# Two pairs of score banks, one bank for all else, and the value embedding added by an accumulating transfer

## What was changed

The score banks become two pairs, each of two banks. VectorE takes the maxima of two S units with one reduction of 1024 columns. An S pair waits until the reduction two pairs back is done.

`m0`, `m1` and `m2` become one bank `m`. All other products of a batch use it one after the other, in an order laid out by `between` on TensorE, each waiting for the reader of the one before. The relative logits are read by VectorE straight from the bank, without a copy on ScalarE.

`near_minus_max`, `finish_attention` and the second half of the row maximum (`c_parts[1]`, `c_used`) move from VectorE to GpSimd. The near arrays are laid out as heads by offsets (h, j) in place of (j, h).

`add_emb_v`, four GpSimd additions per batch, goes. `v_near` is first filled with the embedding rows by one transfer, and then the windows of the V rows are added to it by an accumulating transfer that GpSimd issues. GpSimd fills `vaug` with one instruction in place of four.

The transfers of a batch and the first projections are in another order: the parts of Q and K are saved and packed before the K and V rows.

```diff
-        s_bank = [... psum_tensor(f"s_bank{i}", [P, T], fp32) for i in range(2)]
+        s_pair = [... psum_tensor(f"s_pair{i}", [P, 2, T], fp32) for i in range(2)]
-        m0, m1, m2 = ... [P, T] each
+        m = ctx.enter_context(nc.psum_tensor("m", [P, T], fp32))
...
             def load_v_near(b):
                 wait(sp, S["near_v_ready"], line(b, TB))
-                sp.dma_start(v_near[:, :, :], windows(v_rows, b)).then_inc(S["v_near_in"], 16)
+                rows = ev_rows[:, :].rearrange("p (o c) -> p o c", o=1).to_broadcast([P, TB, J * E])
+                sp.dma_start(v_near[:, :, :], rows).then_inc(S["v_near_filled"], 16)
...
             def s_unit(b, q, u):
-                    four = (0, 1) < (q, u) < (2, 2)
-                    wait(pe, S["max_ready"], done - 3 if four else done - 1)
+                if u % 2 == 0:
+                    wait(pe, S["max_ready"], PAIRS * (QUADS * b + q) + u // 2 - 1)
                 g, n = u // TB, u % TB
-                bank = max_bank(q, u)
+                bank = s_pair[u // 2 % 2][:, u % 2, :]
...
+            def between(b, q, u, last):
+                    if (q, u) == (0, 1):
+                        transposes_xn(b + 1)
+                    if (q, u) == (0, 3):
+                        pe.wait_ge(S["xnT_ready"], b + 2)
+                        project_T(m, 0)
+                    if (q, u) == (0, 7):
+                        pe.wait_ge(S["qkT_ready"], 2 * (b + 1) + 1)
+                        project_T(m, 1)
+                    if (q, u) in ((0, 12), (0, 14), (1, 0)):
+                        n = ((0, 12), (0, 14), (1, 0)).index((q, u)) + 1
+                        pe.wait_ge(S["nat_ready"], TB * (b + 1) + n)
+                        project(m, n)
...
+                        elif q == 2 and not last:
+                            pe.wait_ge(S["near_ready"], 2 * (b + 1) + 1)
...
+                        transpose_o(b, q - 1)
...
-            def add_emb_v(b):
-                pool.wait_ge(S["v_near_in"], 16 * (b + 1))
-                for n in range(TB):
...
-                    own.did(pool.tensor_tensor(v4, v4, e4, ALU.add))
+            def add_v_windows(b):
+                pool.wait_ge(S["kv_saved"], 32 * (b + 1))
+                pool.wait_ge(S["v_near_filled"], 16 * (b + 1))
...
+                pool.dma_start(v_near[:, :, :], windows, accum_op=ALU.add).then_inc(S["v_near_in"], 16)
...
-            def max_unit(b, q, u):
-                dve.tensor_reduce(neg_max[:, q % 2, u // TB, u % TB:u % TB + 1], max_bank(q, u)[:, :], AX.X, ALU.max, negate=True)\
+            def max_pair(b, q, k):
+                dve.tensor_reduce(neg_limits[:, q, g, n:n + 2, 0], s_pair[k % 2][:, :, :], AX.X, ALU.max, negate=True)\
                     .then_inc(S["max_ready"], 1)
...
-            def row_maximum(b, q, step):       # four small instructions on VectorE
+            def row_maximum(b, q):             # two on VectorE, then second_part on GpSimd
+                dve.tensor_reduce(neg_c[:, :, :].rearrange("p g n -> p (g n)"), limits, AX.X, ALU.min)\
+                    .then_inc(S["row_max_ready"], 1)
+                dve.tensor_reduce(c_parts[:, 0, :, :].rearrange("p g n -> p (g n)"), limits, AX.X, ALU.min)\
+                    .then_inc(S["row_max_ready"], 1)
```

More of the change, by code:

```diff
@@ L354, in _ @@
             pack(zero, 0, 0)
-            load_k_near_half(zero, 1)
-            for q in (1, 2):
-                pack(zero, q, 0)
+            save_kv(zero)
+            pack(zero, 1, 0)
+            wait(sp, S["pads_written"], 64)
+            load_k_near(zero)
+            pack(zero, 2, 0)
             save_xnT(zero)
+            wait(sp, S["ev_rows_ready"], 1)
             load_v_near(zero)
@@ L363, in body @@
                 nxt = after(b)
+                pack(b, 3, line(b, units))
                 if not first:
                     load_v_near(b)
-                pack(b, 3, line(b, units))
                 if not last:
                     save_xnT(nxt)
+                    save_parts(nxt)
+                    pack(nxt, 0, line(b, units, UNITS))
                     save_kv(nxt)
                     load_k_near(nxt)
-                    save_parts(nxt)
-                    for q in range(QUADS - 1):
+                    for q in (1, 2):
                         pack(nxt, q, line(b, units, UNITS * (q + 1)))
@@ L414, in project, with project_T, relative @@
                     .then_inc(S["nat_ps"], 1)
-            def project_T(b, n):
-                pe.wait_ge(S["nat_ready"], TB * b + 3 + n)
-                pe.matmul((m1, m2)[n][:, :], wcat[:, n * E:(n + 1) * E], xnT[:, :], start=True, stop=True)\
+            def project_T(bank, n):
+                pe.matmul(bank[:, :], wcat[:, n * E:(n + 1) * E], xnT[:, :], start=True, stop=True)\
                     .then_inc(S["qkT_ps"], 1)
[L422 to L433, removed]
+            def relative(bank, k):
+                for n in (2 * k, 2 * k + 1):
+                    at_edge = n in (0, TB - 1)
+                    cols = bank[:, (n - 2 * k) * JH:(n - 2 * k + 1) * JH]
+                    ins = pe.matmul(cols, qT[:, n * P:(n + 1) * P], ek_block[:, :, :].rearrange("p h j -> p (h j)"),
+                                    start=True, stop=not at_edge)
+                    if at_edge:
+                        ins = pe.matmul(cols.rearrange("p (h j) -> p h j", j=J), ident[:, :],
+                                        edge[:, n // (TB - 1), :].rearrange("p (j h) -> p h j", h=H), start=False, stop=True)
                 ins.then_inc(S["rel_ps"], 1)
@@ L492, in transpose_o @@
                 pe.wait_ge(S["pvT_ready"], QUADS * b + q + 1)
[L494 to L497, removed]
                 for n in range(TB):
-                    ins = pe.transpose(m0[:, n * P:(n + 1) * P], pvT[:, n * P:(n + 1) * P], ident[:, :])
+                    ins = pe.transpose(m[:, n * P:(n + 1) * P], pvT[:, n * P:(n + 1) * P], ident[:, :])
                 ins.then_inc(S["o_ps"], 1)
@@ L527, in _ @@
             pe.wait_ge(S["scaled"], 2)
+            pe.wait_ge(S["xnT_ready"], 1)
+            for n in range(2):
+                project_T(st_bank[n], n)
             pe.wait_ge(S["bias_ready"], 1)
             for n in range(TB):
-                project(0, n)
-            for n in range(2):
-                project_T(0, n)
+                project((m, s_pair[1][:, 0, :], s_pair[1][:, 1, :], s_pair[0][:, 0, :])[n], n)
             pe.wait_ge(S["block_ready"], 1)
-            for n in range(TB):
-                relative(0, n)
+            pe.wait_ge(S["qkT_ready"], 2)
+            pe.wait_ge(S["nat_ready"], TB)
+            for k in range(2):
+                relative((m, st_bank[1])[k], k)
             pe.wait_ge(S["masks_ready"], 2)
@@ L539, in _ @@
                     s_unit(0, q, u)
-                    if q == 1 and u == 1:
+                    if q == 1 and u == 3:
+                        pe.wait_ge(S["near_ready"], 2)
                         transpose_c(0, 0)
+            def between(b, q, u, last):
+                first = isinstance(b, int) and b == 0
+                cT_before = QUADS * b + q + 1
+                o_before = QUADS * b + q - 1
+                if not last:
+                    if (q, u) == (0, 1):
+                        pe.wait_ge(S["cT_ready"], cT_before)
+                        if not first:
+                            pe.wait_ge(S["x_res_ready"], b - 1)
+                        transposes_xn(b + 1)
[4 more added lines that the diff above has]
+                        pe.wait_ge(S["qkT_ready"], 2 * (b + 1) + 1)
+                        wait(pe, S["o_raw_ready"], QUADS * b)
+                        project_T(m, 1)
+                    if (q, u) == (0, 10):
+                        pe.wait_ge(S["cT_ready"], cT_before + 1)
+                        project(m, 0)
+                    if (q, u) in ((0, 12), (0, 14), (1, 0)):
+                        n = ((0, 12), (0, 14), (1, 0)).index((q, u)) + 1
+                        pe.wait_ge(S["nat_ready"], TB * (b + 1) + n)
+                        project(m, n)
+                    if (q, u) == (2, 3):
+                        if isinstance(b, int) and b == B - 2:
+                            pe.wait_ge(S["route_kept"], 1)
+                        else:
+                            pe.wait_ge(S["cT_ready"], cT_before)
+                        relative(m, 0)
+                    if (q, u) == (2, 9):
+                        pe.wait_ge(S["cT_ready"], cT_before + 1)
+                        relative(m, 1)
+                if u == 5:
+                    if q == 0 and not first:
+                        if last:
+                            pe.wait_ge(S["cT_ready"], cT_before)
+                            pe.wait_ge(S["x_res_ready"], b - 1)
+                        else:
+                            pe.wait_ge(S["qkT_ready"], 2 * (b + 1) + 1)
+                        transpose_o(b - 1, QUADS - 1)
+                    if q > 0:
+                        if q == 1 and not last:
```

(149 more changed lines are left out.)

363 lines of the change are left out of this document (135 added, 228 removed).

## The computation

```python
xn = layernorm(x)
q, k, v = heads(xn @ Wq + bq) * D**-0.5, heads(xn @ Wk + bk), heads(xn @ Wv + bv)   # D = 8
p = softmax(q @ k.T + to_absolute(q @ emb_rel_k.T))          # 9 near columns per row
att = (p @ v + to_relative(p) @ emb_rel_v) @ Wo + bo
route = top2_masked(softmax(xn @ w_gate + b)) / sum_over_batches * 8
ids = top_k(route, 256)                                      # per expert and batch
ffn = scatter_add(gelu(xn[ids] @ W1 + b1) @ W2 + b2)
out = x + att + ffn
```

## Baseline

| | us |
|---|---|
| median of 3 runs | 754.84 (753.87 to 755.05) |
| span of the profiled execution, first to last instruction | 750.6 |
| busy: TensorE / VectorE / ScalarE / GpSimd | 613.2 / 616.1 / 391.0 / 475.9 |
| share of the span | 82% / 82% / 52% / 63% |
| mean granted TensorE clock, as a share of full speed | 0.941 |

### One profiled run, no edit

One profiled execution on the slowest core, in us unless ns is written; L12 is line 12 of the kernel. 1 busy time (PEld: TensorE's weight loads), 2 busy tenths in 40 slices (PEclk: granted clock), 3 DMA queues, 4 the chain that ended last, 5 costly groups with the idle time before them and its releaser, 6 DMA issues. The chain is left out here.

```text
span 750.6 us, 13424 instructions
## 1 busy us (share of the span) xinstructions
PE 613.2 (82%) x3892; PEld 263.4 (35%) x3892; DVE 616.1 (82%) x1110; ACT 391.0 (52%) x754; POOL 475.9 (63%) x446
## 2 busy tenths in 40 slices
PE   0435778998899889988999899989997977798697
PEld 0211233333433343434333433343333322232366
DVE  6639889979798889887997899799978999989511
ACT  1200455666467646763676467646764544466221
POOL 6244566959676967695869687868785786309000
PEclk9957799999999999998999999999998998999799
DMA  5445151146114601461135203520352013001011
GB/s 167 133 127 169 50 198 48 48 156 216 35 48 164 220 32 45 163 216 41 36 144 206 79 33 119 216 96 33 120 211 102 33 38 153 29 30 44 14 57 56
DMA packets 38516, 77.44 MB, mean 103 GB/s; under 512 B 3347, under 2 KB 22419, under 8 KB 38486
## 3 DMA queue, kind: packets, MB, share of 16 engines
q1 hardware_dynamic: 37110, 75.84, 28.8%
q10 hardware_dynamic: 1376, 1.23, 0.6%
HBM read 61.79 MB, written 14.75 MB: 102 GB/s over the span
## 5 line engine op out<-in xcount | busy, mean ns | idle before, releaser
L702 ACT ACTIVATE PT<-st_bank 128x512 f32<-128x512 f32 x512 | 295.8, 598 | 185.3 <-PE st_bank L474 175.2
L988 DVE TENSOR_REDUCE neg_max<-s_bank 128x1 f32<-128x512 f32 x384 | 256.6, 680 | 80.5 <-PE s_bank L461 80.1
L459 PE MATMUL s_bank<-K,Q 128*128 128x512 bf16 x384 | 153.7, 401 | 79.7 <-DVE neg_max L988 59.0
L472 PE MATMUL st_bank<-Q,K 128*128 128x512 bf16 x512 | 198.6, 389 | 4.5 <-ACT PT L702 3.8
L486 PE MATMUL pv_bank<-PT,vaug 128*9 128x512 f32 x1024 | 138.2, 613 | 1.1 <-ACT PT L702 0.9
L834 POOL TENSOR_TENSOR qk_prod<-k_near,nat 128x1152 f32<-128x1152 f32 x32 | 86.6, 2707 | 65.8 <-DVE near_qk L968 59.5
L459 PEld LDWEIGHTS s_bank<-K,Q 128*128 128x128 bf16 x384 | 37.7, 98 | 240.6 <-DVE neg_max L988 169.2
L474 PE MATMUL st_bank<-band_b,ident_b 128*128 128x136 bf16 (+1 forms) x512 | 115.1, 225 | 0.0
L874 POOL TENSOR_TENSOR v_near<-v_near,rest_data 128x1152 f32<-128x1152 f32 x32 | 78.8, 2495 | 49.6 <-DMA v_near<-v_rows 49.6
L859 POOL TENSOR_TENSOR pv_prod<-v_near,near_p 128x1152 f32<-128x1152 f32 x32 | 70.1, 2192 | 50.3 <-ACT near_p L729 47.9
L461 PE MATMUL s_bank<-band_b,ident_b 128*128 128x132 bf16 (+1 forms) x384 | 87.8, 229 | 0.0
(11 more groups left out here) (166 smaller groups left out, 869.0 us busy)
## 6 DMA issues: line engine op xcount, KB each, us to landing
k_near<-k_rows SPq DMA_DIRECT2D x16, 1152.0 KB, 6.7
v_near<-v_rows SPq DMA_DIRECT2D x8, 2304.0 KB, 8.0
Q<-q_parts_dram SPq DMA_DIRECT2D x32, 288.0 KB
K<-k_parts_dram SPq DMA_DIRECT2D x96, 96.0 KB
q_parts_dram<-q_parts SPq DMA_DIRECT2D x24, 128.0 KB, 4.5
k_parts_dram<-k_parts SPq DMA_DIRECT2D x24, 128.0 KB, 2.6
k_rows<-nat SPq DMA_DIRECT2D x8, 256.0 KB, 2.3
v_rows<-nat SPq DMA_DIRECT2D x8, 256.0 KB, 2.7
```

What stands on the lines that cost most here:

```text
L459: pe.matmul(bank[:, :], Q[:, q, g, n * P:(n + 1) * P], K[:, q, g, :], start=True, stop=True)
L472: pe.matmul(bank[:, :], K[:, q, g, n * P:(n + 1) * P], Q[:, q, g, :], start=True, stop=True)
L702: act.activation(PT[:, n, g, :], st_bank[u % 2][:, :], ACT.Exp).then_inc(S["exp_ready"], 1)
L988: dve.tensor_reduce(neg_max[:, q % 2, u // TB, u % TB:u % TB + 1], max_bank(q, u)[:, :], AX.X, ALU.max, negate=True)\
```

## Measured

The kernel now needs 11.2% more time.

The changed kernel takes 838.33 us (836.86 to 839.6 over four runs) where the kernel before takes 754.94 us: a ratio of 1.1121, 95% interval 1.1092 to 1.1151. The forecast was 713 us, so 83 us were lost where 42 were to be won.

The account below looks back on a forecast made before the run. TensorE was taken to set the pace in the batches, held up most by VectorE. From 755 us, 34 us of waits for maxima and 8 us from earlier packing and a less loaded VectorE gave 713 us, 686 to 746 in 8 of 10.

Parts of the forecast that it names:

- the one on GpSimd: GpSimd in the batches: loses four additions of 2.53 us per batch and their load wait, gets back slightly less work.
- VectorE's relief: VectorE in the batches: falls from about 67 to some 50 us per batch, leaving a pair a whole pair of slack.
- two thirds of TensorE's waits for maxima: TensorE's waits in the batches: 8%, or 51 us over 630 us, of which two thirds, 34 us, count as won.
- the earlier packing at the start: Packing in the first 60 us: with a less loaded VectorE beside the expert search, it may give 8 us.
- The rival named in the forecast: Bank `m` in the batches: 152 uses each holding TensorE 0.4 us cost about 61 us, giving 774 us; slower 0.10.

## Review

### Why the prediction was wrong

**The main cause is the accumulating transfer.** With the V windows loaded plainly again and the embedding added on GpSimd, the changed kernel falls from 838.3 to 771.7 us. Put alone into the kernel before, the fill and the accumulating transfer raise it from 754.8 to 801.3 us, although GpSimd is then relieved of 68 us. The forecast's step that failed is the one on GpSimd, that it loses four additions of 2.53 us per batch and their wait for the load and gets back slightly less work. That counted an instruction saved and gave the transfers in its place no price. The fill takes the place of the plain value load (15.1 us to landing, against 15.3 for a plain load in the same queue order); the accumulating transfer comes on top, 18.2 us to landing and 12.2 us of all sixteen transfer engines in every batch.

**What it costs is what stands behind it.** The save of the K and V rows is issued 6 us after the accumulating transfer and lands in 17.6 us instead of 2.7; the K windows, the products on GpSimd (25.6 us of waiting), the sums on VectorE (18.3 us) and, through VectorE's order, TensorE's S units follow. A batch grew from 75.9 to 86.9 us (V rows saved at 113.10 and, six batches on, at 634.63 us). Of the 17.6 us, 2.7 are the save's own, and with the packing ahead of it it takes 8.4; the rest is the accumulating transfer. With that transfer issued only once the first K windows had landed, and the fill unchanged, the rows landed in 8.4 us and the kernel took 792.0 us: 46 us hang on when it runs, and 20 more separate that run from the plain load.

The Trainium skill, "DMA: Bandwidth & Descriptors", section on queues, rings and completion order, says that a transfer engine takes turns between its queues packet by packet. By that alone the 256 KB of a save would pass beside the large transfer; the trace does not show it. From 365.5 to 372 us 270 packets of the accumulating transfer started and 12 of SyncE's queue, which had issued the packing from 364.95 us on, and the V rows landed at 387.1 us, 6 us after the accumulating transfer's end.

**The gap also cost clock.** TensorE was granted full clock up to 381 us, worked 4.89 of the next 18 us, and was granted 0.50 to 0.78 until 405 us, so work after the gap ran slower too. The mean granted clock fell from 0.941 to 0.886. Over the six batches between the saves named above, TensorE is busy 420.4 of 521.5 us, where it was 410.1 of 455.7: of the 66 us lost there about 55 are idle time, and about 10 are the same products taking longer.

**VectorE's relief was sized well and was worth nothing.** A pair's maximum was put at 1.15 us and measures 1.22; the row-maximum instruction that took 1.26 us on VectorE takes 0.23 us on GpSimd; VectorE's busy time fell by 128 us. The forecast turned that into two thirds of TensorE's waits for maxima, 34 us. With the plain load and the rows saved ahead of the packing, where the windows are no longer late, VectorE still has 82 us less to do than before (534.0 in place of 616.1); yet the kernel takes 757.6 us, a batch 75.9 us as before, and TensorE waits 32.1 us in 450 for maxima where it waited 33.5. So those waits did not scale with VectorE's load. In that run VectorE is idle for 103.6 us waiting for S, twice as long as before. In those 450 us TensorE's longest waits for maxima are 2.7 us, and in the chain of one batch gate steps of 1.3 to 2.1 us stand before them. Whether spreading those steps would win the rest was not tried.

**The new order of the transfers was booked as a gain and was a loss.** The forecast gave the earlier packing at the start, with a less loaded VectorE in the expert search, 8 us. With the plain load and the rows saved ahead of the packing, the first exponential of the first batch starts at 85.9 us where it started at 76.3, and that of the second batch is level (157.4 against 156.2): nothing was won at the start. Behind the last exponential 47.7 us are left in place of 58.4, but the last two batches take 17 us more, so at the end more was lost than won. In the batches, saving the K and V rows behind the first packing cost 12 to 14 us (771.7 against 757.6 us, in two sets of runs). The old order was no remedy: with the plain load it gave 796.7 us, since this kernel projects those rows last and the packing then waits for them.

**The rival named in the forecast, the single bank for everything else, was not the main loss.** It was priced at 61 us and 774 us in all. With the bank kept, the other two costs removed bring the kernel to within 1.0060 of before (1.0025 to 1.0094). The bank's turns are not free all the same: in the last batch TensorE waits 16.8 us in one go until VectorE, in the midst of the expert search, has read `m`. The kernel before has no wait of TensorE over 4.2 us in that batch. What bank, pairs and moved work each weigh was not separated.

### What to carry to other kernels

Moving an addition from an engine into a transfer is not free because the engine looks relieved: price the transfer by its landing time and by the share of the transfer engines that it takes, and list what must pass those engines meanwhile. Small transfers that feed an in-order chain (here 256 KB that a 25 us wait hung on) are what a large one beside them delays. And busy time taken from an engine shortens the path only where its waits come from load; compare the wait itself, not the share, after the change.

### What the runs showed of the hardware

The accumulating transfer of 2.3 MB of float32 took 15.5 to 21.8 us to land in the median of each of the four runs that had it, against 8.0 us for the plain load in the kernel before. Issue on GpSimd was cheap, 1.3 us. A plain fill of the same size from rows in on-chip memory, each read four times, landed in 10.7 us at the place in the queue where the load from DRAM took 8.0, and in 15.1 us where that took 15.3: no cheaper, though it reads nothing from DRAM. While the accumulating transfer ran, from 365.5 to 372 us, 270 of its packets started beside 12 of the queue of SyncE, which had transfers issued. Two reductions of 512 columns (682 ns each) cost 142 ns more than one over two banks (1,222 ns). On GpSimd one instruction over four blocks (128x128, 399 ns) replaced four of 240 to 245 ns.
